# A mixture-of-experts layer on TensorE: the moving rows of the steady products read from last column to first, and their PSUM banks written in that order

## The diff under test

In `mm1` and `mm2` the moving operand (`x_hi`, `x_lo`, `h_hi`, `h_lo`) and the PSUM destination (`z_ps`, `y_ps`) are both addressed with a step of -1 along the 512 columns. Column 511 of the row is read first and its result is written to column 511 of the bank first. What lies in each PSUM column at the end is what lay there before. Weights, order of the instructions and semaphores are the same.

```diff
-                z = z_ps[:, q % ZB]
+                z = z_ps[:, q % ZB, ::-1]
                 ks = slice(k * P, (k + 1) * P)
                 for j in range(NJ):
-                    hi, lo = x_hi[:, t % 2, j], x_lo[:, t % 2, j]
+                    hi, lo = x_hi[:, t % 2, j, ::-1], x_lo[:, t % 2, j, ::-1]
                     nc.tensor.matmul(z, w1_hi[:, e, j, ks], lo, start=(j == 0), stop=False)
...
-                    y = y_ps[:, m]
+                    y = y_ps[:, m, ::-1]
...
-                    nc.tensor.matmul(y, w2_hi[:, e, k, ms], h_lo[:, slot], start=first, stop=False)
-                    nc.tensor.matmul(y, w2_lo[:, e, k, ms], h_hi[:, slot], start=False, stop=False)
-                    ins = nc.tensor.matmul(y, w2_hi[:, e, k, ms], h_hi[:, slot], start=False, stop=last)
+                    nc.tensor.matmul(y, w2_hi[:, e, k, ms], h_lo[:, slot, ::-1], start=first, stop=False)
+                    nc.tensor.matmul(y, w2_lo[:, e, k, ms], h_hi[:, slot, ::-1], start=False, stop=False)
+                    ins = nc.tensor.matmul(y, w2_hi[:, e, k, ms], h_hi[:, slot, ::-1], start=False, stop=last)
```

## What the kernel has to compute

```python
def _L0_conv_ref(x, gate_w, gate_b, w1, b1, w2, b2):        # x: group-normalised
    x_flat = x.transpose(0, 2, 3, 1).reshape(-1, c)
    scores = jax.nn.softmax(x_flat @ gate_w + gate_b, -1)
    top_v, top_i = jax.lax.top_k(scores, K)                 # K = 2 of 4 experts
    top_w = jax.nn.softmax(top_v, -1)
    wmap = top_w.T.reshape(K, b, h, w)
    present = (top_i[:, :, None] == jnp.arange(e)[None, None, :]).any(0)
    coef = jnp.einsum('ke,kbhw->ebhw', present.astype(x.dtype), wmap)
    hdn = jax.nn.relu(jnp.einsum('bchw,edc->ebdhw', x, w1) + b1[:, None, :, None, None])
    y = jnp.einsum('ebdhw,eod->ebohw', hdn, w2) + b2[:, None, :, None, None]
    out = jnp.einsum('ebohw,ebhw->bohw', y, coef)
    return out
x = x + _L0_conv_ref(_gn(x), ...)
```

## Baseline

| | before |
|---|---|
| time, median of 3 runs | 2458.68 us (2458.65 to 2459.15) |
| span of the profiled execution | 2456.9 us |
| PE busy | 2443.2 us (99%), 11368 matmuls |
| PE weight loads, beside the matmuls | 2012.2 us (82%) |
| DVE busy | 1372.8 us (56%) |
| ACT busy | 462.6 us (19%) |
| share of 16 DMA engines of the main queue | 22.3% |
| granted TensorE clock | at its full level in every slice |

### One profiled run, no edit

The page is one execution under the profiler, slowest core; times in us unless marked ns, Lnnn a source line. Parts: engine busy times, 40 slices in busy tenths (PEclk is TensorE's granted clock), DMA queues, the critical chain, the costliest instruction groups (busy, mean ns, idle before and its releaser), DMA issues.

```text
span 2456.9 us, 27415 instructions
## 1 busy us (share of the span) xinstructions
PE 2443.2 (99%) x11368; PEld 2012.2 (82%) x11368; DVE 1372.8 (56%) x2637; ACT 462.6 (19%) x735; POOL 53.3 (2%) x36
## 2 busy tenths in 40 slices
PE   8999999999999999999999999999999999999999
PEld 6888888888888888888888888888888888888887
DVE  8755546455554656546555464555546465465443
ACT  3211111111211121111111121112111211111111
POOL 0000000000000000000000000000000000000000
PEclk9999999999999999999999999999999999999999
DMA  5222022211222113121220223112221131212210
GB/s 185 90 85 100 28 90 83 102 67 51 75 85 92 67 51 119 41 92 67 86 98 27 91 80 105 67 51 71 89 92 67 51 115 45 92 67 67 78 47 26
DMA packets 127516, 189.55 MB, mean 77 GB/s; under 512 B 16032, under 2 KB 80800, under 8 KB 127392
## 3 DMA queue, kind: packets, MB, share of 16 engines
q1 hardware_dynamic: 127392, 187.80, 22.3%
HBM read 146.03 MB, written 41.75 MB: 76 GB/s over the span
## 4 chain that ended last, share of the span: by engine, by line
PE 98%; DVE 1%; DMA 1%; ACT 0%; issue 0%; POOL 0%; SPq 0%; DVEq 0%; POOLq 0%
PE y_ps L473 16%; PE y_ps L474 16%; PE y_ps L475 16%; PE z_ps L454 16%; PE z_ps L455 16%; PE z_ps L456 16%; PE g_ps L313 1%; PE z_ps L431 0%; DMA rows<-rows_dram 0%; DMA x_raw<-in_x 0%; DMA rows_dram<-wrow 0%; PE z_ps L894 0%; POOL rstd L280 0%; DVE res L530 0%; DVE h_lo L512 0%
## 5 line engine op out<-in xcount | busy, mean ns | idle before, releaser
L501 DVE SCALAR_TENSOR_TENSOR hid<-z_ps,b_sb,rows 128x512 f32<-128x512 f32 x583 | 435.9, 748 | 871.7 <-PE z_ps L456 745.7
L508 ACT ACTIVATE h_hi<-hid 128x512 fp32r<-128x512 f32 x588 | 369.7, 631 | 1737.2 <-DVE hid L501 1731.7
L473 PE MATMUL y_ps<-h_lo,w_hi 128*128 128x512 f32 x1764 | 686.5, 389 | 0.6 <-DVE h_lo L512 0.6
L475 PE MATMUL y_ps<-h_hi,w_hi 128*128 128x512 f32 x1764 | 686.2, 389 | 0.0
L474 PE MATMUL y_ps<-h_hi,w_lo 128*128 128x512 f32 x1764 | 686.2, 389 | 0.0
L454 PE MATMUL z_ps<-x_lo,w_hi 128*128 128x512 f32 x1737 | 677.7, 390 | 0.0
L455 PE MATMUL z_ps<-x_hi,w_lo 128*128 128x512 f32 x1737 | 676.2, 389 | 0.0
L456 PE MATMUL z_ps<-x_hi,w_hi 128*128 128x512 f32 x1737 | 675.8, 389 | 0.0
L512 DVE SCALAR_TENSOR_TENSOR h_lo<-hid,h_hi 128x512 fp32r<-128x512 f32 x588 | 400.9, 682 | 2.9 <-ACT h_hi L508 2.7
L473 PEld LDWEIGHTS y_ps<-h_lo,w_hi 128*128 128x128 f32 x1764 | 331.1, 188 | 70.4 <-DVE h_lo L512 1.0
L475 PEld LDWEIGHTS y_ps<-h_hi,w_hi 128*128 128x128 f32 x1764 | 331.1, 188 | 68.9
(11 more groups left out here) (102 smaller groups left out, 322.8 us busy)
## 6 DMA issues: line engine op xcount, KB each, us to landing
rows<-rows_dram SPq DMA_DIRECT2D x48, 1280.0 KB, 8.1
x_raw<-in_x SPq DMA_DIRECT2D x62, 588.0 KB, 6.0
res<-in_x SPq DMA_DIRECT2D x18, 768.0 KB, 5.6
out<-res SPq DMA_DIRECT2D x17, 768.0 KB, 4.3
rows_dram<-w_in SPq DMA_DIRECT2D x30, 98.0 KB
w_in<-in_w SPq DMA_DIRECT2D x3, 576.0 KB, 10.6
res<-in_x SPq DMA_DIRECT2D x2, 744.0 KB, 6.6
out<-res SPq DMA_DIRECT2D x2, 744.0 KB, 4.0
```

Source lines behind the costliest of these rows:

```text
L473: nc.tensor.matmul(y, w2_hi[:, e, k, ms], h_lo[:, slot], start=first, stop=False)
L475: ins = nc.tensor.matmul(y, w2_hi[:, e, k, ms], h_hi[:, slot], start=False, stop=last)
L501: nc.vector.scalar_tensor_tensor(hid[:, q % HIDS], z_ps[:, q % ZB], b1_sb[:, e, k:k + 1], coef, ALU.add, ALU.mult).then_inc(scaled, 1)
L508: nc.scalar.activation(h_hi[:, q % RING], hid[:, q % HIDS], ACT.Relu).then_inc(hhi_ready, 1)
```

## Timing with the edit

The edit cost 2.8% of the run time.

| | before | after |
|---|---|---|
| time, median | 2458.66 us (2458.53 to 2459.15) | 2526.81 us (2526.68 to 2527.17) |
| ratio to before, 95% interval | | 1.0277 (1.0264 to 1.0290) |
| time of the profiled execution | not given | 2526.78 us |
| span of the profiled execution | 2456.9 us | 2524.9 us |
| PE busy | 2443.2 us | 2511.1 us |

What follows compares the result with a forecast made beforehand. The prediction took TensorE to bound the kernel, its 10503 turned products making 2378 us, and expected an unchanged pitch: 2458.7 + 0 = 2458.7 us, range 2454 to 2500, with chances 0.04 faster, 0.62 within 0.2%, 0.34 slower.

Steps and rivals of the forecast that it cites:

- TensorE bounds the kernel, in one unbroken stream of products: Whole kernel: TensorE makes 98% of the chain that ended last; its two layers show only 0.6 us idle.
- Each ns of the pitch: Both layers: 10503 products at 0.2264 us make 2378 us, so each ns on the pitch is 10.5 us.
- A row with step -1 streams at the same pitch: Moving rows of both layers: columns stay neighbours, nothing is skipped, same number of words touched; + 0 us.
- A reversed PSUM bank streams at the same pitch: PSUM destinations of both layers: columns stay neighbours and both sides turn together, so the pitch stays; + 0 us.
- The order in which a bank fills frees nobody earlier or later: PSUM readers: they wait for a whole bank; VectorE is idle 871.7 us before its read of z_ps.
- The rival of two cycles per column: Reversed row or bank: pitch grows by 213 ns, time 4700 us; some slowing was given 0.34 in all.
- The milder one in the sentence behind it: Each turned product: a fixed start-up of a few ns, 10 to 40 us in all; some slowing 0.34.

## Looking back

### Why the prediction was wrong

**Main cause.** Reading the moving row from its high end to its low end makes the products stand 233.3 instead of 226.6 ns apart from start to start, and TensorE has nothing to hide that behind: over 10503 products the time went from 2458.66 to 2526.81 us, 6.5 ns for each. With only the read turned the kernel took 2527.31 us; with only the PSUM write turned it took 2458.77 us.

**TensorE bounds the kernel, in one unbroken stream of products.** Right. The 68.0 us of the span are in TensorE's busy time (67.9 us), at the full granted clock in both kernels, with no wait added.

**Each ns of the pitch (the distance from one product's start to the next) is 10.5 us.** Right within 3%: the pitch of the steady stream grew by 6.67 ns, which would be 70.0 us, and the time grew by 68.15 us. The few longer steps gave 1.9 us back.

**A row with step -1 streams at the same pitch, since its columns are neighbours and the words touched are the same.** This is the step that failed. The argument counted words and left out their order. The rows of before held nothing with which to price a reversed read: every moving row in them ran forward. Part of it was true. Turned inside each four columns (16 bytes) alone, the kernel took 2458.80 us. But with whole fours read from last to first it took 2527.07 us, and with runs of 16 columns from last to first 2527.33 us, although each run was read forward.

**A reversed PSUM bank streams at the same pitch.** Right: with only the bank written from last column to first the kernel took 2458.77 us. The Trainium skill, Advanced Engine Details and Errata, section PSUM Cachelines, asks for every two consecutive elements to be contiguous; by this run a step of -1 doesn't break that.

**The order in which a bank fills frees nobody earlier or later.** Right: VectorE's read of a bank kept its 748 ns, and its idle time before it only grew, from 871.7 to 925.4 us, with TensorE's slower pace.

**The rival of two cycles per column, because columns are joined only in rising order, 4700 us.** It didn't come, by far: a product of 512 columns grew by 16 cycles and not by 512, and falling order inside the fours cost nothing. The milder one in the sentence behind it, a fixed start-up of a few ns per product, came nearest and was too small: it was put at 10 to 40 us and measured 68. The range ended at 2500 us, just above its 40. Whether the price is a fixed sum is not settled by the one other width tried. Cut from 512 to 448 columns, the reversed products gave back 26.5 ns each, the bare 64 columns at 0.4167 ns, and on average kept 20.0 ns beyond their columns, which fits a fixed sum. But they took 202 or 203 ns and 210 or 211 ns in turn, and most of the forward products of that width took 202 or 203 ns as well, so about half of the reversed ones paid nothing over those. And in all they cost 41.75 us over forward products of the same width, where a fixed sum would cost 68 and a price per column 60.

**What stays open.** Why the order of the 16-byte groups costs. It is not a price for each step back (31 in a row cost as much as 127 or 511), nor a start inside a 16-byte group as such (the rows turned inside each four start at column 3), nor a second dimension in the row. The two halves swapped cost nothing (2458.79 us) and runs of 16 from last to first cost everything. These two differ in how often the row steps back (1 and 31), in where it starts (column 256 and 496) and in where it ends (column 255 and 15); which of the three counts was not tried, and neither were runs of 32 to 128 columns. A row's end and the next row's start, or the weight load that runs beside it, may be what the order meets, but no run here shows it.

The Trainium skill, Advanced Engine Details and Errata, section SBUF Cachelines, names 16-byte lines in SBUF, and full speed as long as subsequent accesses stay on a line. The run with columns turned only inside the fours agrees (no cost). The reversed row has its four accesses to each line too and yet costs 6.5 ns a product, so something other than hits per line decides here.

### What to carry to other kernels

Where TensorE is 98% of the chain, a few ns on each product show in full in the time: price them as the number of products times the ns, and read the price from start to start. If a transposed or mirrored order is needed, put the reversal on the PSUM side, which was free here (2458.77 us), and not on the moving operand (2527.31 us); leaving it to an engine with slack was not tried. A pattern that no row of the trace shows has no price there, and that it touches the same words does not give it one.

### What the runs showed of the hardware that was not expected

- A moving row read from last to first cost 6.5 to 6.7 ns a product (226.6 to 233.3 ns from start to start), 16 cycles at 2.4 GHz: 6.7 / 0.4167. A PSUM bank written from last to first cost nothing.
- Swapped halves of a moving row and columns turned inside each 16 bytes were free; runs of 4 and of 16 columns from last to first cost the same as the fully reversed row (2527.07 and 2527.33 us beside 2527.31).
- A forward row of 508 columns that starts at column 3 took 230.0 ns a product, longer than 512 columns from column 0 (226.6 ns): 18.3 ns beyond its columns instead of 13.3. Whether the start, the end or the width does it is not shown.
- The fp32r products of 512 columns stand 226.6 ns apart, 13.3 ns over their columns at one per cycle. The Trainium skill, TensorE: Matmul & The Clock Gate, section Back-to-back issue gap, has N / 2.4 + 2.5 ns for the warm gap of single products, which gives an estimate of 215.8 ns; in this stream, where each product has a weight load of 188 ns beside it, the measurement is 226.6.
- At 448 columns the steps are not equal. Forward they follow a pattern of five with a mean of 202.6 ns (15.9 beyond the columns), reversed they alternate between 202 or 203 and 210 or 211 ns. At 512 columns the steady steps are equal, forward and reversed.
